# Feature work spread over three slots and placed between two mixed tiles, in an eight-core attention tower

**Profiler page.** The page is one execution under the profiler, slowest core; times in us unless marked ns, Lnnn a source line. Parts: engine busy times, 40 slices in busy tenths (PEclk is TensorE's granted clock), DMA queues, the critical chain, the costliest instruction groups (busy, mean ns, idle before and its releaser), DMA issues.

```text
span 328.3 us, 6560 instructions; the slowest of 8 cores (326.2 to 328.3 us)
## 1 busy us (share of the span) xinstructions
PE 275.4 (84%) x2388; PEld 252.8 (77%) x2388; DVE 275.8 (84%) x616; ACT 209.2 (64%) x422; POOL 191.5 (58%) x227
## 2 busy tenths in 40 slices
PE   1697524478999799999999999999999999999970
PEld 0687424368998798898788799789999998699970
DVE  2486989799798999998999999899999873578882
ACT  2052610776686788788588888758787768936440
POOL 6076001877646778756566784665654544268892
PEclk9999755559899999999999999999999999999995
DMA  4823000000000000000000000000000000000002
GB/s 137 221 83 65 17 1 0 2 2 0 0 2 0 2 1 2 2 1 2 0 3 2 0 2 0 3 1 3 2 0 2 0 2 2 2 2 0 2 15 46
DMA packets 6075, 5.17 MB, mean 16 GB/s; under 512 B 4404, under 2 KB 5660, under 8 KB 6044
## 3 DMA queue, kind: packets, MB, share of 16 engines
q1 hardware_dynamic: 5501, 4.17, 5.0%
q10 hardware_dynamic: 543, 0.59, 0.7%
HBM read 3.24 MB, written 0.51 MB: 11 GB/s over the span
## 4 chain that ended last, share of the span: by engine, by line
PE 36%; DVE 33%; issue 12%; ACT 8%; DVEq 0%
PE ps L805 17%; DVE fx L1391 8%; PE ps L730 6%; DVE Fh L1400 5%; DVE nmax L1489 4%; PE ps L820 4%; PE ps L835 2%; ACT ps L965 2%; ACT prob L1011 2%; DVE fkh L1417 1%; PE ps L727 1%; PE ps L758 1%; DVE fg L1434 1%; DVE Fl L1407 1%; ACT probT L1020 1%
## 5 line engine op out<-in xcount | busy, mean ns | idle before, releaser
L1180 POOL TENSOR_TENSOR Fl<-fx,Fh 128x496 fp32r<-128x496 f32 x80 | 100.1, 1252 | 64.2 <-DVE Fh L1400 64.0
L805 PE MATMUL ps<-fkh,Fh 128*124 128x248 f32 x384 | 73.0, 300 | 8.1 <-ACT Fh L1097 4.6
L965 ACT ACTIVATE ps<-fq,mix 128x496 f32<-128x496 f32 x96 | 64.3, 681 | 16.4 <-DVE fx L1391 16.2
L1391 DVE SCALAR_TENSOR_TENSOR fx<-fg,mix,ps 128x496 f32<-128x496 f32 x96 | 69.0, 720 | 5.0 <-ACT ps L965 4.8
L805 PE MATMUL ps<-fkh,Fl 128*124 128x248 f32 x384 | 66.6, 283 | 0.5 <-POOL Fl L1180 0.4
L805 PE MATMUL ps<-fkl,Fh 128*124 128x248 f32 x384 | 66.5, 283 | 0.0
L1400 DVE CAST Fh<-fx 128x496 fp32r<-128x496 f32 x93 | 63.6, 684 | 0.0
L805 PEld LDWEIGHTS ps<-fkh,Fh 128*124 128x124 f32 x384 | 55.4, 191 | 10.6 <-issue 4.8
L1011 ACT ACTIVATE prob<-ps,nmax 124x248 f32<-124x248 f32 x128 | 52.4, 462 | 13.6 <-DVE nmax L1489 13.4
L805 PEld LDWEIGHTS ps<-fkh,Fl 128*124 128x124 f32 x384 | 54.4, 189 | 1.1 <-POOL Fl L1180 0.6
L805 PEld LDWEIGHTS ps<-fkl,Fh 128*124 128x124 f32 x384 | 54.8, 191 | 0.0
(11 more groups left out here) (231 smaller groups left out, 479.9 us busy)
## 6 DMA issues: line engine op xcount, KB each, us to landing
halved<-in_halved SPq DMA_DIRECT2D x1, 936.0 KB, 12.6
xt<-in_x SPq DMA_DIRECT2D x3, 250.0 KB
late<-in_late SPq DMA_DIRECT2D x1, 644.0 KB, 13.5
zs<-zh SPq DMA_DIRECT2D x8, 62.0 KB, 2.0
zs<-zl SPq DMA_DIRECT2D x8, 62.0 KB, 2.3
out_dram<-h_all SPq DMA_DIRECT2D x4, 124.0 KB
weights<-in_weights SPq DMA_DIRECT2D x1, 256.0 KB, 13.6
xt<-in_x ACTq DMA_DIRECT2D x1, 250.0 KB
```

Of the source, the lines that this page charges most:

```text
L805: mm = pe.matmul(dst, F_[:, u % 2, o, ft, b * N + t * NT:b * N + (t + 1) * NT], k_[:, par, ft, b * N:(b + 1) * N], start=n == 0, stop=n == ...
L965: nc.scalar.activation(part(n), fq[:, (par + shift) % 2, ft, :], ACT.Copy, scale=mix[:, 0, ft, head:head + 1]).then_inc(part_ready, 1)
L1180: gp.tensor_tensor(Fl[:, u % 2, o, ft, :], fx[:, k % 4], Fh[:, u % 2, o, ft, :].bitcast(F32), ALU.subtract).then_inc(lo_ready[True], 1)
L1391: nv.scalar_tensor_tensor(out=fx[:, k % 4], in0=fg[:, (par + shift) % 2, ft, :], scalar=mix[:, 1, ft, head:head + 1], in1=part(n), op0=ALU ...
```

**Old kernel.**

| | before |
|---|---|
| time, median of 3 runs | 330.47 us (330.42 to 330.61) |
| profiled execution: span of its slowest core | 328.3 us |
| spans of the 8 cores in it | 326.2 to 328.3 us |
| PE busy | 275.4 us (84%) |
| DVE busy | 275.8 us (84%) |
| ACT busy | 209.2 us (64%) |
| POOL busy | 191.5 us (58%) |
| chain that ended last | PE 36%, DVE 33%, issue 12%, ACT 8% |

**Task.**

```python
qgr, _ = jnp.linalg.qr(q); kgr, _ = jnp.linalg.qr(k)
attn_grass = jnp.einsum('bhnd,bhmd->bhnm', qgr, kgr) ** 2 * grassman_scale
dots = jnp.einsum('bhnd,bhmd->bhnm', q, k)
a = jnp.concatenate([dots * scale, dots ** 2 * riem_scale, attn_grass], axis=1)
...                                   # batch norm of the 24 channels
a = jnp.einsum('oc,bcnm->bonm', conv_w, a) + conv_b[None, :, None, None]
out = jnp.einsum('bhnm,bhmd->bhnd', jax.nn.softmax(a, axis=-1), v)
```

**Modification.** ScalarE's task of a new feature did up to four operations in one slot; now the slot of the task copies the product out of PSUM (and makes qs), and the second tile's square and copy follow in the next two slots (`second_tile`). In slots with two steps, ScalarE does the first `scaled`, the exponentials, then the second `scaled`; VectorE does the first step, the feature or finishing task, then the second step. VectorE's T_Q2 waits for qs instead of the whole second tile. The high and low part of k's tile 0 are made in slot 10 instead of slot 8.

```diff
+        def tile_at(s, k):
+            return (s // 4 + 1) * TILES + k
...
# ScalarE
+                    def square_g(q, par):
+                        nc.scalar.activation(fg[:, par, 2, :], ga[:], ACT.Square).then_inc(tile2_ready[T_G1], 1)
                     def feature(count, k, q, par):
...
                             nc.scalar.copy(ga[:], ps[:, side_bank(k, q), 0:PW]).then_inc(side_free, 1)
-                            act.wait_ge(side_free, count + 1)
-                            nc.scalar.activation(fg[:, par, 2, :], ga[:], ACT.Square).then_inc(tile2_ready[k], 1)
+                            if q == 0:
+                                act.wait_ge(side_free, count + 1)
+                                square_g(q, par)
                         else:
                             bias = fb[:, 0:1] if k == T_Q1 else fb[:, FT:FT + 1]
-                            tile2 = fq[:, par, 2, :] if k == T_Q1 else kx[:, 0, :]
                             nc.scalar.activation(qa[:], ps[:, SIDE, 0:PW], ACT.Identity, bias=bias).then_inc(side_free, 1)
-                            act.wait_ge(side_free, count + 1)
                             if k == T_Q1:
-                                nc.scalar.copy(qs[:], qa[:])
-                            nc.scalar.activation(tile2[0:C], qa[0:C], ACT.Square)
-                            nc.scalar.copy(tile2[C:], qa[C:]).then_inc(tile2_ready[k], 1)
+                                act.wait_ge(side_free, count + 1)
+                                nc.scalar.copy(qs[:], qa[:]).then_inc(qs_high, 1)
+                    def second_tile(p, par, s):
+                        q, par = p + 1, 1 - par
+                        if s == T_Q1 + 1:
+                            nc.scalar.activation(fq[0:C, par, 2, :], qa[0:C], ACT.Square)
+                        if s == T_Q1 + 2:
+                            nc.scalar.copy(fq[C:, par, 2, :], qa[C:]).then_inc(tile2_ready[T_Q1], 1)
+                        if s == T_G1 + 1:
+                            act.wait_ge(side_free, task_base(p) + T_G1 + 1)
+                            square_g(q, par)
+                        if s == T_K1 + 1:
+                            act.wait_ge(side_free, task_base(p) + T_K1 + 1)
+                            nc.scalar.activation(kx[0:C, 0, :], qa[0:C], ACT.Square)
+                        if s == T_K1 + 2:
+                            nc.scalar.copy(kx[C:, 0, :], qa[C:]).then_inc(tile2_ready[T_K1], 1)
...
-                        steps(p, s, lambda p, k: scaled(p, k + 1, par))
+                        two = STEPS_AT[s % 4]
+                        scaled(p, tile_at(s, two[0]) + 1, par)
                         if not (first and s == 0):
                             exps(S - 1)
+                        if len(two) == 2:
+                            scaled(p, tile_at(s, two[1]) + 1, par)
...
+                        if not last:
+                            second_tile(p, par, s)
                         slot_task(p, par, s, first, last, feature, finish)
# GpSimd
-                    def low_k(q, par, n, ft):
-                        pool.wait_ge(kh_ready, FT * q + n + 1)
+                    def low_k(q, par, n, ft, done):
+                        pool.wait_ge(kh_ready, FT * q + done)
...
-                                pool.wait_ge(kl_ready, FT * q + 2)
+                                pool.wait_ge(kl_ready, FT * q + 1)
...
                         if k == T_K2:
-                            low_k(q, par, 0, 2)
-                            low_k(q, par, 1, 0)
+                            low_k(q, par, 1, 0, 1)
...
                         if s == FEATURES and not last:
-                            low_k(p + 1, 1 - par, 2, 1)
+                            low_k(p + 1, 1 - par, 0, 2, 2)
+                            low_k(p + 1, 1 - par, 2, 1, 3)
# VectorE
-                            if k in (T_Q2, T_K2):
-                                dve.wait_ge(tile2_ready[k - 1], q + 1)
+                            if k == T_Q2:
+                                dve.wait_ge(qs_high, q + 1)
...
-                        if k == T_K2:
-                            split_k(q, par, 0, 2)
...
-                        steps(p, s, lambda p, k: step(p, k, par))
+                        two = STEPS_AT[s % 4]
+                        step(p, tile_at(s, two[0]), par)
                         slot_task(p, par, s, first, last, feature, finish)
+                        if len(two) == 2:
+                            step(p, tile_at(s, two[1]), par)
                         if s == FEATURES and not last:
+                            dve.wait_ge(tile2_ready[T_K1], p + 2)
+                            split_k(p + 1, 1 - par, 0, 2)
                             dve.wait_ge(unit_row, 2 * (p + 1) + 2)
                             split_k(p + 1, 1 - par, 2, 1)
```

More of the change, by code:

```diff
@@ L506, in score_bank @@
             return S % SCORE_BANKS
+        def tile_at(s, k):
+            return (s // 4 + 1) * TILES + k
         def tile_stepped(s):
-            return (s // 4 + 1) * TILES + STEPS_AT[s % 4][-1]
+            return tile_at(s, STEPS_AT[s % 4][-1])
         def tile_of(p, k):
```

**Predicted.** VectorE and TensorE were taken to share the limit. Shorter second casts, 0.63 us in 13 slots, summed to 8.2 us; half, 4.1 us, was credited, nothing for ScalarE or k's casts, giving 326.4 us, range 322.5 to 329.8.

**Effect.** Change in run time: -1.7%.

The kernel after takes 325.46 us (324.90 to 325.97, 4 runs) against 330.51 us (330.42 to 330.61, 4 runs) for the kernel before in the same session: a ratio of 0.9832, 95% interval 0.9806 to 0.9857, or 5.05 us less.

What follows compares the result with a forecast made beforehand.

Steps and rivals of the forecast that it cites:

- The second cast waits for GpSimd: In two-tile slots, VectorE's second cast to Fh takes 1.04 us behind GpSimd's Fl; with the feature between, about 0.41 us.
- 13 slots at 0.63 us, 8.2 us in all: Two-tile slots with a feature or finish between the steps: each saves 0.63 us on its second cast, 8.2 us over 13.
- Half of it credited, since TensorE has little to spare: TensorE, with 0.2 to 1.7 us to spare in 12 to 14, caps the better VectorE order: 4.1 us credited.
- The moved casts of k counted as neutral: Moving casts of k on VectorE, one from slot 8 to slot 10, was given no gain or loss.
- Nothing from ScalarE: ScalarE's spreading and earlier exponentials shift work on an engine with slack; given nothing beyond that.
- The way to the other side: VectorE reaches the feature before TensorE delivers it, starving next slots: 0.3 us in each of 13 slots, 334 us; slower 0.11.

**Why the time was right and three of its steps were not.**

The main cause of the 5.05 us is VectorE's order, the feature or finishing task between the two mixed tiles, above all in slot 8 of the three pairs that build features. By itself the order takes the kernel from 330.59 to 321.77 us, in those three slots alone from 330.76 to 325.43 us, and with the order put back the rest of the change reaches only 329.26 us. The change as a whole gives less than its best part, because it also moves a cast of k from slot 8 to slot 10.

Slots are timed here from VectorE's row maximum at the end of one slot to that of the next, and the loop from the first of these 64 to the last.

- **The second cast waits for GpSimd: right.** In slot 2 the cast fell from 1.04 to 0.41 us once the 0.72 us product stood before it. In the traces of before and after, taken one by one, 125 of the 204 casts to Fh and of k take over 0.45 us, and all 125 end 0.27 to 0.33 us after an instruction of GpSimd ends; of the 79 shorter ones 7 do. The Trainium skill ("SBUF — State Buffer", section "Who interferes with whom") says that a copy or cast of VectorE that uses two ports and a GpSimd operation share a port pair, and whichever issues second stands still until the first is done. The trace agrees with that wait; which ports these casts use no run here shows. The wait is part of the cast's recorded length and not idle time.
- **13 slots at 0.63 us, 8.2 us in all: the sum came near, its terms did not.** With the order alone the kernel gained 8.8 us, its loop 9.1 us. Slot 8 of three pairs, with slot 9 behind it, gave 1.95 us each, 5.9 us together, where the sum had 0.63 each. The missed term was a wait of VectorE for ScalarE, 1.14 us in slot 8, that the product and the casts of k now fill, and a cast in slot 9 that fell from 1.45 to 0.47 us. The ten other slots, 6.3 us in the sum, kept 1.9 us. Slots 2 and 6 gave 0.48 to 0.65 us each, 4.1 us together, but slots 3 to 5 and 7 behind them took 2.2 us back. Slot 10 gave 1.1 us in two pairs, and slot 11 took 1.0 us of it back: there a cast grew from 0.47 to 1.45 us behind GpSimd, so the wait had moved and not gone. The last pair's slot 8 gave 0.29 us, and its slot 9 took 0.28 back. A further 1.4 us was in no term: on the slowest core of the kernel before, TensorE ran about 3.4 us at the lower clock in slots 3 to 5 of the first pair (granted clock 0.61 from 83 to 86 us, 1.00 on another core), and no core of the kernels with the new order in every slot did. On cores without that stretch the loop fell from 204.9 to 200.7 us with the whole change, and to 197.3 us with the order alone.
- **Half of it credited, since TensorE has little to spare: wrong in size.** The sum was cut from 8.2 to 4.1 us for TensorE's sake; the order alone delivered 8.8. The reason held behind slots 2 and 6: in slots 3 to 5 of the second pair the row maxima came to wait 1.06 us for TensorE, 0.18 us before. It did not hold in slots 8 and 9: TensorE limits them now (7.00 of 7.00 us busy), but not before 1.95 us was gained there.
- **The moved casts of k counted as neutral: wrong.** With ScalarE's part undone, so that the order and the moved cast are left, the kernel took 325.69 us; the order without the moved cast took 321.77. The move costs 3.9 us: slots 8 and 9, which TensorE limits, last 6.98 us in both, and slots 10 and 11, which VectorE limits, grow from 7.41 to 8.61 us in the second pair and by as much in the two others that build features. There two casts of k take 1.79 us, the second behind GpSimd's Fl, where one took 0.41. Put at the head of slot 10 the cast did not wait, but a cast of slot 12 then did, for 0.97 us, and the kernel took 324.67 us.
- **Nothing from ScalarE: right beside the new order.** With ScalarE's part undone the time was 325.69 against 325.46 us, inside both intervals. In the old order ScalarE's part and the moved cast together shorten slots 8 and 9 from 8.93 to 7.03 us: the wait for ScalarE in slot 8 goes, and in slot 9 a cast falls from 1.45 to 0.47 us with one product of k less on GpSimd ahead of it. The new order removes the same two losses, so the gains do not add. What ScalarE's part gives without the moved cast was not run.
- **The way to the other side: small.** VectorE did wait for TensorE's product in slot 8, by 0.27 us, and slots 8 and 9 shortened all the same.

The forecast of 326.4 us thus stands near 325.46 by luck: the gain of the order was put at 4.1 us and was 8.8, the move of the cast was put at nothing and cost 3.9, and the two errors cancelled. What stays open is why TensorE's clock falls on some cores in the old order, and whether another slot would take the cast of k for less.

**What to carry to other kernels.**

Where two engines block each other and the wait hides in an instruction's length, put work that needs neither between the instruction that sets the other engine going and the next one that would collide with it. Before work is moved from one slot to another, ask for both slots which engine ends last there: here, beside the new order, a cast left a slot that TensorE limits and entered one that VectorE limits, and cost 3.9 us with the instruction count unchanged. Time the slots behind as well: of 4.1 us that slots 2 and 6 gained, the next slots took 2.2 us back. And test the parts of a bundled change by themselves: here the best part alone was 3.7 us faster than the bundle.

**What the runs showed that was not expected.**

A cast of 128 x 496 that takes 0.41 us alone takes up to 1.45 us behind a GpSimd operation of 1.25 us, and in the profile that is busy time: VectorE's busy sum fell from 275.8 to 270.9 us on the same 616 instructions. Counted over 0.41 us each, the long casts hold about 29 us of waiting before and 23 us after (an estimate from the two traces). Two casts in a row are not twice one: with GpSimd ready to start between them, they took 1.79 us, and 1.03 us where GpSimd was already near the end of its product. And the slowest core can be slow for its clock: in the kernel before, 3.4 us at the lower level cost one core 1.4 us, and no core of the kernels with the new order in every slot had such a stretch in slots 3 to 5.
